# Three projections and a gate half moved to other places in TensorE's order, in a pair-staged recurrent block

## The chip, the cores and the metric

The kernel runs on one core of one Trainium2 chip. The metric is device time in microseconds (us), the median of several executions, and lower is better. A stretch of the profile below is given in us from the start of the profiled execution's span. All tensors are fp32 but for the quantised branch, whose operands are bf16 in the array.

## The reference

The input x is 16 sequences of 512 tokens with 128 features. What is computed, cut to what matters here:

```
xn  = layernorm(x)
a   = rmsnorm(xn) * norm1_w
z, xBC, dt = split(a @ in_proj.T)            # 256, 256 + 2*16, 4
u, B, C = split(silu(causal_conv4(xBC)))     # u: 256 = 4 heads x 64; B, C: 16, each normalised
for every token, head and state (16 a head): # an oscillating recurrence
    S  = 1 / (1 + dt^2 * A)
    w  = S * (w - dt * A * y + dt * B * u);  y = y + dt * w;  o = y . C
h   = xn + ((o + D * u) * silu(z)) @ out_proj.T
s   = h + (silu(hn @ gate.T) * (hn @ up.T)) @ down.T      # hn = rmsnorm(h) * norm2_w, 352 wide
g   = silu(int8-quantised xn @ weight_q.T * scales + bias)
out = x + s * g
```

## The kernel before

The 16 sequences are worked on in 8 pairs of 2 sequences (1024 tokens, 8 chunks of 128). The program has 9 stages, one for k = -1 to 7. Stage k finishes pair k, from the scores of its recurrence to its output, and does the front of pair n = k + 1 (the projections by `win`, the convolution, the angles and decays from which keys and queries come) and the first norms and front tokens of pair k + 2. Stage -1 only fills this pipeline, and stage 7 has a body of its own (`last_stage`). The stages 0 to 6 run the same list, but that stage 6 has no pair k + 2 to normalise. Stage 0 begins near 57 us; from then on a stage takes some 51.5 us; stage 2 goes from about 160 to 211 us.

There is no scheduler. Each of the five engines has its list written out by hand, in a function `stage(k, par)` of its own (TensorE's at line 726, ScalarE's at 1036, VectorE's at 1302, GpSimd's at 366, the DMA queue's on SyncE at 269), works through it strictly in that order, and waits on semaphores. So a matmul that waits holds back all that stands behind it on TensorE. PSUM is cut in five tiles that are used over and over: W0, W1, W2 (1024 columns, one half of 512 for each sequence of the pair), X and Y (512 columns).

The pieces of TensorE's list that the change touches, and who stands at their ends:
- `project_sequence(W, w, par, b)` (line 438; its matmul is recorded as L440) projects one sequence of 512 tokens by 128 columns of `win` into half b of W; `project` calls it for both halves and counts a semaphore up. The first half of the channels of u goes into W1 (semaphore `u_mm`), the first half of z into W2 (`z_mm`). `z_last` (L671) projects the rest of z, one sequence each, into X and Y, which also counts `z_mm` up.
- `keys_to_tokens(k, 1)` (L489) transposes keys into Y; `outputs_within(k, 1, 0)` (L530) is the first half of the second sequence's products within chunks: it waits for VectorE's masked scores (`gs_ready`) and for `skip_added`, as it writes W0, from which VectorE's `add_skip` (L1192) reads. `state_terms` (L515) goes into X, which VectorE's `advance_state` (L1184) scans.
- `output_projection` (L552) makes the mixer's output, VectorE's `add_mixer` (L1210) adds it into h. ScalarE's `squares` (L851), GpSimd's `factors_of_h` (L335) and VectorE's `rms_normalise_h` (L1228, into `hnx`) make the normalised h, each once per sequence.
- `normalised_to_features` (L582) transposes it into W0, one half per sequence, and ScalarE's `evacuate_hnT` (L855) copies each half to `hnT`. `gate_up_sequence(k, W, which, f, b)` (line 565, recorded as L567) is the gate (which = 0, into W0) or the up matmul (which = 1, into W2) of one third f of the 352 channels for sequence b; it is one matmul of 128 x 512. `gate_up` calls it for b = 0 and 1, waits for `hnT_ready` ahead of each of the first two, and counts `gu_mm` up after the second.

ScalarE's list in that part of a stage (the table for silu is loaded right ahead of it):

```
squares(k, 1)
last_tap(n, 0, nxt)
evacuate_hnT(k, W0[:, 0:SEQ], 0)
silu_z(n, W2)
evacuate_hnT(k, W0[:, SEQ:T], 1)
gate(0)
silu_z_last(n, 0, X[:])
silu_z_last(n, 1, Y[:])
if has_norm(k):
    normalise(k + 2, par)
```

`gate(0)` (L1062) waits for the gate matmuls of both sequences and applies silu to the whole of W0; `silu_z_last` is L977; `normalise` is eight instructions, L964. VectorE's `rms_normalise` (L1134, tile `xr`) waits for the last of these.

Of the kernel before, what the change touches and what calls it, by code (L numbers as in the profile page):

```python
# [26 lines left out]
P = 128  # L27
# [6 lines left out]
NH, DH, NS = 4, 64, 16  # L34
DI = NH * DH
# [34 lines left out]
def build(nc, x, w_in, w_rep, w_gu, w_out, w_down, w_q, cols, rows, out):  # L70
# [3 lines left out]
    with ExitStack() as ctx:  # L74
# [10 lines left out]
        win = sb("win", [P, 2 * DI + 2 * NS])  # L85
# [78 lines left out]
        W0 = ps("W0", [P, T])  # L164
        W1 = ps("W1", [P, T])
        W2 = ps("W2", [P, T])
        X = ps("X", [P, SEQ])
# [267 lines left out]
        def _(pe):  # L435
# [6 lines left out]
            def project(W, w, par, sem):  # L442
                for b in range(BP):
                    i_ = project_sequence(W, w, par, b)
                i_.then_inc(sem, 1)
# [41 lines left out]
            def keys_to_tokens(k, b):  # L487
                for j in range(CB - 1):
                    i_ = transpose(Y[:, P * j:P * j + P], ke[:, CB * b + j, :], ident)  # L489
                i_.then_inc(keT_mm, 1)  # L490
# [29 lines left out]
            def outputs_within(k, b, c_):  # L520

                if b:
                    pe.wait_ge(skip_added, 4 * k + c_ + 1)
                pe.wait_ge(gs_ready, NH * (2 * k + b) + 2 * c_ + 2)


                for j in range(CB):
                    for e in range(2):
                        hh = 2 * c_ + e
                        i_ = mm(W0[DH * e:DH * e + DH, SEQ * c_ + P * j:SEQ * c_ + P * j + P],  # L530
                                uT[:, CB * b + j, DH * hh:DH * hh + DH], gs[:, hh, P * j:P * j + P], start=(j == 0),
                                stop=(j == 0), skip_group_check=True)
                i_.then_inc(within_mm, 1)
# [44 lines left out]
            def normalised_to_features(k, W, b):  # L578

                pe.wait_ge(hn_ready, 2 * k + b + 1)  # L580
                for j in range(CB):
                    i_ = transpose(W[:, P * j:P * j + P], hn[:, CB * b + j, :], ident)  # L582
                i_.then_inc(hnT_mm, 1)
# [86 lines left out]
            def z_last(n, par, b, W):  # L670
                mm(W, win[:, P:DI], xrT[:, par, b, TAPS - 1:], start=True, stop=True).then_inc(z_mm, 1)  # L671
# [54 lines left out]
            def stage(k, par):  # L726
                n, nxt = k + 1, 1 - par
                has_n = has_next(k)
                if not has_cur(k):
                    first_stage()  # L730
                    return
                if not has_n:
                    last_stage(k, par)
                    return
                pe.wait_ge(xrT_ready, 2 * n + 2)
                if k == 0:

                    pe.wait_ge(keT_ready, 1)
                    pe.wait_ge(uT_ready, 2)
                sum_squares(n)  # L740
                scores(k, 0, 1)
                pe.wait_ge(dt_ready, n + 1)
                state_terms(k, 0)
                if k == 0:
                    pe.wait_ge(sz_ready, 3)
                reused(pe, s_ready, 2 * k)
                outputs_within(k, 0, 0)
                scores(k, 1, 0)
                outputs_within(k, 0, 1)
                scores(k, 1, 1)  # L750
                quantised_to_features(n)
                outputs_from_state(k, 0)
                pe.wait_ge(xqT_ready, n + 1)
                keys_to_tokens(k, 1)
                outputs_within(k, 1, 0)
                state_terms(k, 1)
                outputs_within(k, 1, 1)
                pe.wait_ge(keT_ready, 2 * k + 2)
                pe.wait_ge(yg_ready, 4 * k + 2)
                output_projection(k, par, 0)  # L760
                outputs_from_state(k, 1)
                pe.wait_ge(gs_ready, NH * (2 * k + 2))
                decays_to_compact(n, W2)
                project(W1, win[:, DI:DI + P], nxt, u_mm)
                pe.wait_ge(yg_ready, 4 * k + 4)
                output_projection(k, par, 1)
                pe.wait_ge(q_c, n + 1)
                project(W2, win[:, 0:P], nxt, z_mm)


                pe.wait_ge(h_ready, 2 * k + 2)
                normalised_to_features(k, W0[:, 0:SEQ], 0)
                pe.wait_ge(state, 2 * k + 2)
                z_last(n, nxt, 0, X[:])
                z_last(n, nxt, 1, Y[:])
                normalised_to_features(k, W0[:, SEQ:T], 1)


                gate_up(k, W0, 0, 0)
                pe.wait_ge(sz_ready, 3 * n + 1)  # L780
                gate_up(k, W2, 1, 0)
                pe.wait_ge(sz_ready, 3 * n + 3)
                quantised_branch(k, par, 0)
                pe.wait_ge(gsilu, 3 * k + 1)
                gate_up(k, W0, 0, 1)
                pe.wait_ge(u_conv, 6 * n + 3)
                project(W1, win[:, DI + P:2 * DI], nxt, u_mm)
                pe.wait_ge(ff_ready, 3 * k + 1)
                gate_up(k, W2, 1, 1)
                pe.wait_ge(gsilu, 3 * k + 2)  # L790
                gate_up(k, W0, 0, 2)
                quantised_branch(k, par, 1)
                pe.wait_ge(ff_ready, 3 * k + 2)
                gate_up(k, W2, 1, 2)

                pe.wait_ge(ke_ready, n + 1)
                pe.wait_ge(g_scaled, NT * (k + 1))
                keys_to_tokens(n, 0)
                if not has_next(n):
                    quantised_branch(n, nxt, 0, X)  # L800
                if has_norm(k):
                    pe.wait_ge(gsilu, 3 * k + 3)
                    front_tokens(k + 2, W0)
                pe.wait_ge(u_ready, 2 * n + 2)
                u_to_tokens(0, n, nxt, W1)
                pe.wait_ge(ff_ready, 3 * k + 3)
                u_to_tokens(1, n, nxt, W2)
                if not has_next(n):
                    pe.wait_ge(keT_ready, 2 * n + 1)
                    quantised_branch(n, nxt, 1)  # L810
                if has_norm(k):
                    pe.wait_ge(keT_ready, 2 * n + 1)
                    front_bc(k + 2, par)
                    front_dt(k + 2, par)

                parts_in_place(n)
                pe.wait_ge(uT_ready, 2 * n + 2)
                pe.wait_ge(gsilu, 3 * k + 3)
                down(k, 0)
                scores(n, 0, 0)  # L820
                down(k, 1)
# [4 lines left out]
        def _(act):  # L826
# [142 lines left out]
                A(u[:, par, c_, :], u[:, par, c_, :], ACT.Silu).then_inc(u_ready, 1)  # L969

            def silu_z(n, W):
                act.wait_ge(z_mm, 3 * n + 1)
                A(sz[:, 0, :], W[:], ACT.Silu).then_inc(sz_ready, 1)

            def silu_z_last(n, b, W):
# [534 lines left out]
```

## Time and profile before

| what | value |
|---|---|
| median of 3 executions | 461.98 us (459.15 to 462.04) |
| the profiled execution, own time | 463.16 us |
| its span (first to last instruction) | 461.4 us |
| granted TensorE clock, mean | 0.959 of full speed |
| TensorE, VectorE, ScalarE, GpSimd busy | 88%, 84%, 70%, 54% of the span |

The profiled execution's own time is 1.76 us above its span, which lies around the instructions. It is 1.18 us above the median of the three. In the rows that follow PE is TensorE's matmul, PEld its weight load, DVE VectorE, ACT ScalarE and POOL GpSimd. "idle before <-releaser" is how long an engine stood still just ahead of a group and what ended that. The starts of matmuls are recorded, while their ends are modelled and include the way through the array, so that ends of one group overlap the next. An fp32 matmul stands as two records of 512 columns (two passes), a transpose as one.

### The profile page before, as it was taken

The numbers are of one execution on the slowest core, as the hardware profiler recorded it, in microseconds if no ns is written. First come the engines' busy times: TensorE is split into PE (matmuls) and PEld (weight loads), VectorE is DVE, ScalarE is ACT, GpSimd is POOL, SyncE is SP. The second block draws the span as 40 slices with busy tenths as digits, with TensorE's granted clock in tenths as the row PEclk, the third lists the DMA queues.
The fourth block names the chain that finished last, engine by engine and source line by source line (L and its number), as shares of the span: only waits on it lengthen the run. The fifth ranks groups of instructions, "written<-read, shape, count | busy, mean of one in ns | idle before, by whom it ended". The sixth has DMA issues, their size and how long they took to land.

```text
span 461.4 us, 12042 instructions
## 1 busy us (share of the span) xinstructions
PE 406.0 (88%) x4978; PEld 262.3 (57%) x4978; DVE 386.0 (84%) x608; ACT 323.6 (70%) x623; POOL 250.0 (54%) x221
## 2 busy tenths in 40 slices
PE   8624899989999989989999989989999999979787
PEld 3212476448743776448644776458644885457645
DVE  5888769799988999799988999899988898636634
ACT  2498857896689776896689776887689777680231
POOL 5152560484838486574837485665838551748050
PEclk9956959999999999999999999999999999999799
DMA  5104300410223030410232030501140030303001
GB/s 174 46 9 104 81 3 9 93 46 25 80 56 82 2 95 9 99 40 26 81 69 69 1 96 9 117 22 50 55 91 2 1 102 17 76 1 95 1 1 45
DMA packets 34134, 24.01 MB, mean 52 GB/s; under 512 B 4640, under 2 KB 29600, under 8 KB 34080
## 3 DMA queue, kind: packets, MB, share of 16 engines
q1 hardware_dynamic: 34080, 23.25, 19.3%
q8 instruction: 39, 0.64, 0.6%
q14 instruction: 15, 0.12, 0.1%
HBM read 9.87 MB, written 4.19 MB: 30 GB/s over the span
## 4 chain that ended last, share of the span: by engine, by line
DVE 40%; PE 24%; ACT 19%; issue 12%; POOL 2%; SPq 1%; DMA 1%; DVEq 0%; ACTq 0%; POOLq 0%
PE W L590 4%; ACT xn L964 4%; PE W L502 3%; DVE gs L1174 3%; PE W L567 3%; DVE u L1192 3%; DVE xr L1134 3%; PE W L530 3%; DVE u L1163 3%; DVE th L1334 2%; DVE bst L1109 2%; DVE xscl L1140 2%; PE W L621 2%; ACT hnx L851 2%; DVE u L1202 2%
## 5 line engine op out<-in xcount | busy, mean ns | idle before, releaser
L567 PE MATMUL W<-hnT,wgu 128*128 128x512 f32 (+1 forms) x168 | 78.3, 602 | 1.3 <-DVE ff L1311 1.0
L1163 DVE SCALAR_TENSOR_TENSOR u<-W,col,u 128x1018 f32<-128x1018 f32 (+2 forms) x48 | 61.3, 1276 | 5.4 <-ACT u L893 4.5
L440 PE MATMUL W<-xrT,win 128*128 128x512 f32 x96 | 47.8, 622 | 4.2 <-DVE qm L1365 4.2
L567 PEld LDWEIGHTS W<-hnT,wgu 128*128 128x128 f32 (+1 forms) x168 | 28.2, 181 | 34.8 <-issue 27.7
L335 POOL TENSOR_TENSOR hst<-hst,mhalf 128x4 f32<-128x4 f32 x16 | 17.6, 1099 | 56.0 <-ACT hnx L851 56.0
L590 PEld LDWEIGHTS W<-wd,ff 128*128 128x128 f32 x360 | 41.4, 191 | 7.4 <-issue 6.7
L590 PE MATMUL W<-wd,ff 128*128 128x128 f32 x360 | 44.0, 278 | 1.1 <-ACT uT L845 1.1
L1174 DVE TENSOR_TENSOR gs<-W,row 128x1024 f32<-128x1024 f32 x32 | 38.7, 1212 | 5.0 <-PE W L502 5.0
L530 PE MATMUL W<-gs,uT 128*64 128x128 f32 x512 | 37.7, 293 | 4.1 <-DVE u L1192 3.7
L428 POOL TENSOR_TENSOR g<-g,hx 128x512 f32<-128x512 f32 x14 | 16.6, 1184 | 45.1 <-DVE hx L1216 45.1
L502 PE MATMUL W<-qcb,kc 32*32 32x32 f32 (+3 forms) x2048 | 36.4, 241 | 0.8 <-issue 0.6
L404 POOL TENSOR_TENSOR ke<-kc,rt 128x1024 f32<-128x1024 f32 x8 | 15.8, 1970 | 38.2 <-issue 24.9
L530 PEld LDWEIGHTS W<-gs,uT 128*64 128x64 f32 x512 | 29.7, 145 | 9.2 <-DVE u L1192 5.7
L502 PEld LDWEIGHTS W<-qcb,kc 32*32 32x32 f32 x2048 | 29.1, 106 | 8.3 <-issue 6.8
L1062 ACT ACTIVATE sg<-W 128x1024 f32<-128x1024 f32 (+1 forms) x21 | 21.4, 1018 | 15.4 <-PE W L567 10.8
L440 PEld LDWEIGHTS W<-xrT,win 128*128 128x128 f32 x96 | 17.4, 194 | 24.4 <-issue 19.4
L414 POOL TENSOR_TENSOR qcb<-q,rt 128x768 f32<-128x768 f32 (+2 forms) x24 | 30.5, 1299 | 0.6
L1192 DVE SCALAR_TENSOR_TENSOR u<-u,col,W 128x512 f32<-128x512 f32 x32 | 22.5, 740 | 5.9 <-PE W L544 5.9
L851 ACT ACTIVATE hnx<-hx 128x129 f32<-128x129 f32 x64 | 19.0, 299 | 9.5 <-DVE hx L1210 9.4
L1311 DVE TENSOR_TENSOR ff<-sg,W 128x1024 f32<-128x1024 f32 (+1 forms) x21 | 25.4, 1208 | 0.0
L1134 DVE TENSOR_TENSOR xr<-xn,st 128x1024 f32<-128x1024 f32 x8 | 16.0, 2002 | 11.1 <-ACT xn L964 10.7
L1202 DVE TENSOR_TENSOR u<-u,sz 128x512 f32<-128x512 f32 x32 | 22.6, 748 | 0.0
(183 smaller groups left out, 1015.5 us busy)
## 6 DMA issues: line engine op xcount, KB each, us to landing
xa<-in_x SPq DMA_DIRECT2D x8, 512.0 KB, 4.0
kc<-kk SPq DMA_DIRECT2D x32, 128.0 KB, 2.4
qf<-qq SPq DMA_DIRECT2D x32, 128.0 KB, 2.4
xf<-in_x SPq DMA_DIRECT2D x8, 512.0 KB, 5.5
out<-res SPq DMA_DIRECT2D x15, 256.0 KB, 3.0
rt<-rx SPq DMA_DIRECT2D x32, 24.0 KB, 1.8
row<-in_rows SPq DMA_DIRECT2D x1, 384.0 KB, 4.1
wgu<-in_w_gu SPq DMA_DIRECT2D x1, 352.0 KB, 3.5
```

What stands on the lines that cost most here:

```text
L414: TT(qc[:, :, i, SUB * (i + 1):].rearrange(blocks, t=SUB), q0b[:, :, i + 1:, :], later.unsqueeze(3).broadcast_to([P, NT, NSUB - 1 - i, SUB ...
L440: return mm(W[:, SEQ * b:SEQ * b + SEQ], w, xrT[:, par, b, TAPS - 1:], start=True, stop=True)
L502: last[e] = mm(W[s0:s0 + SUB, SEQ * e + P * j + s0:SEQ * e + P * j + P], kc[r, CB * b + j, s0:s0 + SUB], qc[r, CB * b + j, i, s0:], start= ...
L530: i_ = mm(W0[DH * e:DH * e + DH, SEQ * c_ + P * j:SEQ * c_ + P * j + P], uT[:, CB * b + j, DH * hh:DH * hh + DH], gs[:, hh, P * j:P * j + ...
L567: return mm(W[0:w, SEQ * b:SEQ * b + SEQ], wgu[:, which, P * f:P * f + w], hnT[:, SEQ * b:SEQ * b + SEQ], start=True, stop=True)
L590: i_ = mm(W0[:, P * j:P * j + P], ff[0:w, f, P * j:P * j + P], wd[0:w, f, :], start=(f == 0), stop=(f == 2))
L851: A(hnx[:, j, :], hx[:, j, :], ACT.Square, accum_out=hst[:, 0, j:j + 1]).then_inc(h_sq, 1)
L1134: V.tensor_tensor(xr[:], xn[:, par], st[:, 4, :].unsqueeze(2).broadcast_to([P, NT, P]), ALU.mult).then_inc(xr_ready, 1)
L1163: V.scalar_tensor_tensor(uv, W[:].rearrange("p (b t) -> p b t", b=BP)[:, :, 0:SEQ - sh], c(C_CW + TAPS * c_ + i), uv, ALU.mult, ALU.add).t ...
L1174: V.tensor_tensor(gs[:, 2 * c_:2 * c_ + 2, :].rearrange("p e (c t) -> p (e c) t", t=P), chunks((W1, W2)[c_][:]), mask2, ALU.mult).then_inc ...
L1192: V.scalar_tensor_tensor(u[:, par, c_, tt], u[:, par, c_, tt], c(C_D + c_), W0[:, SEQ * c_:SEQ * c_ + SEQ], ALU.mult, ALU.add).then_inc(sk ...
L1202: V.tensor_tensor(u[:, par, c_, tt], u[:, par, c_, tt], sz[:, c_, tt], ALU.mult).then_inc(yg_ready, 1)
```

## The change

Only orders on TensorE change, with the one number by which ScalarE finds the first half of z:
- The first sequence's half of the next u (`project_sequence(W1, ..., 0)`) goes from its place ahead of the second output projection to a place right ahead of `outputs_within(k, 1, 0)`. It waits for `gs_ready`, by which the scores in W1 have been read.
- The first sequence's part of the rest of z (`z_last(n, nxt, 0, X)`) goes from behind the first transposes of h to a place ahead of the second output projection. As it now counts `z_mm` up before the first half of z does, `silu_z` waits for one more for all pairs but the first.
- In the feed-forward's start, the gate matmul of the first sequence now stands between the transposes of the first and of the second sequence's h, and the up matmul of the first sequence stands ahead of the gate matmul of the second.

```diff
--- before.py
+++ after.py
@@ -752,6 +752,9 @@
                 outputs_from_state(k, 0)
                 pe.wait_ge(xqT_ready, n + 1)
                 keys_to_tokens(k, 1)
+
+                pe.wait_ge(gs_ready, NH * (2 * k + 1) + 2)
+                project_sequence(W1, win[:, DI:DI + P], nxt, 0)
                 outputs_within(k, 1, 0)
                 state_terms(k, 1)
                 outputs_within(k, 1, 1)
@@ -761,7 +764,9 @@
                 outputs_from_state(k, 1)
                 pe.wait_ge(gs_ready, NH * (2 * k + 2))
                 decays_to_compact(n, W2)
-                project(W1, win[:, DI:DI + P], nxt, u_mm)
+                project_sequence(W1, win[:, DI:DI + P], nxt, 1).then_inc(u_mm, 1)
+                pe.wait_ge(state, 2 * k + 2)
+                z_last(n, nxt, 0, X[:])
                 pe.wait_ge(yg_ready, 4 * k + 4)
                 output_projection(k, par, 1)
                 pe.wait_ge(q_c, n + 1)
@@ -770,15 +775,17 @@
 
                 pe.wait_ge(h_ready, 2 * k + 2)
                 normalised_to_features(k, W0[:, 0:SEQ], 0)
-                pe.wait_ge(state, 2 * k + 2)
-                z_last(n, nxt, 0, X[:])
                 z_last(n, nxt, 1, Y[:])
+                pe.wait_ge(hnT_ready, 2 * k + 1)
+                gate_up_sequence(k, W0, 0, 0, 0)
                 normalised_to_features(k, W0[:, SEQ:T], 1)
 
 
-                gate_up(k, W0, 0, 0)
                 pe.wait_ge(sz_ready, 3 * n + 1)
-                gate_up(k, W2, 1, 0)
+                gate_up_sequence(k, W2, 1, 0, 0)
+                pe.wait_ge(hnT_ready, 2 * k + 2)
+                gate_up_sequence(k, W0, 0, 0, 1).then_inc(gu_mm, 1)
+                gate_up_sequence(k, W2, 1, 0, 1).then_inc(gu_mm, 1)
                 pe.wait_ge(sz_ready, 3 * n + 3)
                 quantised_branch(k, par, 0)
                 pe.wait_ge(gsilu, 3 * k + 1)
@@ -969,7 +976,8 @@
                 A(u[:, par, c_, :], u[:, par, c_, :], ACT.Silu).then_inc(u_ready, 1)
 
             def silu_z(n, W):
-                act.wait_ge(z_mm, 3 * n + 1)
+
+                act.wait_ge(z_mm, 3 * n + (2 if n else 1))
                 A(sz[:, 0, :], W[:], ACT.Silu).then_inc(sz_ready, 1)
 
             def silu_z_last(n, b, W):
```

The same in the order of TensorE's instructions; `xN` counts a row's equals, and the names are those of the PSUM tile that is written and of what is read. First the place in the middle of a stage, where keys (`ke`) are transposed and the second sequence's products (`gs`, `uT`) begin; the difference between before and now:

```order
 L544 MATMUL W<-q,sbd 64x128 x12
 L489 MATMUL Y<-row,ke 128x128 x3
+L440 MATMUL W<-xrT,win 128x512
 L530 MATMUL W<-gs,uT 64x128 x8
 L515 MATMUL X<-uT,keT 32x64 x12
```

One matmul of u (two passes) now stands between the transposes of the keys and the products. Next the place ahead of the second output projection (`wo`), the difference again:

```order
 L453 MATMUL W<-bcn,selc 64x256 x4
-L440 MATMUL W<-xrT,win 128x512 x2
+L440 MATMUL W<-xrT,win 128x512
+L671 MATMUL X<-xrT,win 128x512
 L552 MATMUL W<-wo,u 128x128 x8
```

Two matmuls of the same shape stand there before and now; one of u has become one of z. Last the start of the feed-forward, with the waits, from the first transposes of h (`hnx`) to the first two gate and up matmuls (`wgu`). Before:

```order
L582 MATMUL W<-row,hnx 128x128 [waits hn_ready,h_ready]
L582 MATMUL W<-row,hnx 128x128 x3
L671 MATMUL X<-xrT,win 128x512 [waits state]
L671 MATMUL Y<-xrT,win 128x512
L582 MATMUL W<-row,hnx 128x128 [waits hn_ready]
L582 MATMUL W<-row,hnx 128x128 x3
L567 MATMUL W<-hnT,wgu 128x512 [waits hnT_ready] x2
L567 MATMUL W<-hnT,wgu 128x512 [waits sz_ready]
L567 MATMUL W<-hnT,wgu 128x512
```

The same stretch now:

```order
L582 MATMUL W<-row,hnx 128x128 [waits hn_ready,h_ready]
L582 MATMUL W<-row,hnx 128x128 x3
L671 MATMUL Y<-xrT,win 128x512
L567 MATMUL W<-hnT,wgu 128x512 [waits hnT_ready]
L582 MATMUL W<-row,hnx 128x128 [waits hn_ready]
L582 MATMUL W<-row,hnx 128x128 x3
L567 MATMUL W<-hnT,wgu 128x512 [waits sz_ready]
L567 MATMUL W<-hnT,wgu 128x512 [waits hnT_ready]
L567 MATMUL W<-hnT,wgu 128x512
```

One z matmul has left the stretch, and the first gate matmul, with its wait for the first copy of h, has gone ahead of the second transposes.

## Rows read from the trace of the kernel before

**Rows 1.** The page: busy time, share of the span, instructions of each engine.

```profile
PE 406.0 (88%) x4978; PEld 262.3 (57%) x4978; DVE 386.0 (84%) x608; ACT 323.6 (70%) x623; POOL 250.0 (54%) x221
```

**Rows 2.** Windows: us, busy of PE, PEld, DVE, ACT, POOL, granted clock, DMA.

```profile
57.00:69.00 12.00, 11.35 (x225) 8.75 (x227) 8.27 (x13) 6.33 (x11) 7.44 (x12) 0.57 0.01 3
85.00:392.00 307.00, 285.89 (x3717) 186.67 (x3716) 283.19 (x421) 241.75 (x468) 187.63 (x150) 1.00 0.21 53
```

**Rows 3.** Waits of DVE, 108 to 392: us in total, times, longest.

```profile
DVE xr L1134 <- ACT xn L964: 7.8, 5, 1.6
DVE hnx L1228 <- POOL hst L335: 6.6, 12, 0.9
```

**Rows 4.** The chain that ended last, stage 2: start, us, what.

```profile
187.60 1.83 PE W L567 x4
...
190.37 1.08 ACT sz L977 x2
191.45 1.57 ACT xn L964 x5
...
194.53 2.17 DVE xr L1134
```

**Rows 5.** Timeline, start of the feed-forward, stage 2: start, us, group [idle before].

```profile
185.86 0.57 ACT L855 ACTIVATE hnT<-W 128x512 f32<-128x512 f32 x1
186.94 0.42 PEld L582 LDWEIGHTS W<-row,hnx 128*128 128x128 f32 x4 [1.19 <-DVE hnx L1228]
187.43 3.69 PE L567 MATMUL W<-hnT,wgu 128*128 128x512 f32 x8
187.63 0.60 ACT L855 ACTIVATE hnT<-W 128x512 f32<-128x512 f32 x1 [0.28 <-PE W L582]
188.28 0.30 PEld L567 LDWEIGHTS W<-hnT,wgu 128*128 128x128 f32 x2 [0.65 <-ACT hnT L855]
188.82 0.19 PEld L567 LDWEIGHTS W<-hnT,wgu 128*128 128x128 f32 x1 [0.24 <-issue]
189.25 0.19 PEld L567 LDWEIGHTS W<-hnT,wgu 128*128 128x128 f32 x1 [0.24 <-issue]
189.45 1.02 ACT L1062 ACTIVATE sg<-W 128x1024 f32<-128x1024 f32 x1 [1.22 <-PE W L567]
```

**Rows 6.** Timeline of stage 2 about the moved u half.

```profile
170.28 0.55 PE L489 MATMUL Y<-row,ke 128*128 128x128 f32 x3 [0.27 <-ACT xqT L942]
171.86 1.09 PE L530 MATMUL W<-gs,uT 128*64 128x128 f32 x16 [1.03 <-DVE u L1192]
172.88 0.54 PE L515 MATMUL X<-uT,keT 128*32 128x64 f32 x24
...
180.41 2.05 PE L552 MATMUL W<-wo,u 128*128 128x128 f32 x16 [0.36 <-DVE u L1202]
...
173.59 0.54 DVE L1184 TENSOR_TENSOR_SCAN sbd<-rho,X 128x192 f32<-128x192 f32 x1
```

**Rows 7.** Timeline, the same place in stages 0, 1, 5 and 6.

```profile
67.71 0.90 PE L489 MATMUL Y<-row,ke 128*128 128x128 f32 x3
68.65 1.11 PE L530 MATMUL W<-gs,uT 128*64 128x128 f32 x16
...
120.52 1.09 PE L530 MATMUL W<-gs,uT 128*64 128x128 f32 x16 [0.53 <-DVE u L1192]
...
325.92 1.09 PE L530 MATMUL W<-gs,uT 128*64 128x128 f32 x16 [0.33 <-DVE u L1192]
...
375.75 0.55 PE L489 MATMUL Y<-row,ke 128*128 128x128 f32 x3 [0.27 <-ACT xqT L942]
...
376.42 1.09 PE L530 MATMUL W<-gs,uT 128*64 128x128 f32 x16
...
379.92 0.43 DVE L1331 TENSOR_SCALAR sr<-sr 128x512 f32<-128x512 f32 x1 [0.31 <-ACT sr L947]
```

**Rows 8.** Timeline of DVE in stage 6: the wait behind the feed-forward's start.

```profile
401.59 1.28 DVE L1163 SCALAR_TENSOR_TENSOR u<-W,col,u 128x1018 f32<-128x1018 f32 x1 [3.69 <-ACT u L893]
```

## The prediction

> **What bounds the kernel now.** I read the page's first part, then the granted clock by windows, the waits of VectorE, the chain that ended last, and last the timeline of one stage in the middle, stage 2, with the same place looked up in the other stages.
>
> The page has TensorE busy for 88% of the span and VectorE for 84% [rows 1]. This alone would name TensorE. The windows between 85 and 392 us (six stages) have both near 93% [rows 2], so what decides is who waits for whom. TensorE stands still in many places of a stage, and VectorE in few: in 284 us from 108 us on its two costly waits are for ScalarE's last normalised tile (7.8 us, 1.6 us in a stage) and for GpSimd's factors of h (6.6 us) [rows 3]. Between these VectorE's instructions stand end to end. A stage's time is thus VectorE's own work and those few waits. Something on TensorE counts only where it makes one of these waits longer or shorter, or makes a new one.
>
> The Trainium skill, Perfetto Trace Analysis, section Identifying the Most-Contended Engine, says that occupancy is a fair measure for VectorE while matmul busy time is a poor one for TensorE. By the rows on the waits the trace agrees: the engine with the lower busy share is the one that stands still least.
>
> The wait of 1.6 us has its cause in the chain of stage 2: the four gate and up matmuls from 187.60, then ScalarE's `silu_z_last` at 190.37, the eight `normalise` from 191.45, then VectorE's `xr` at 194.53 [rows 4]. The timeline shows what stands ahead: the second transposes of h load their first weights at 186.94, as VectorE's normalised h comes out; ScalarE's second copy begins at 187.63, after a wait of 0.28; it ends at 187.63 + 0.60 = 188.23; the second gate matmul loads its weights at 188.28; ScalarE's silu of the gate begins at 189.45, after a wait of 1.22 [rows 5]. From there ScalarE has no gap up to the last normalised tile (189.45 + 1.02, then 190.37, 191.45 and so on to 194.5), and VectorE is waiting at its end. So each 0.1 us by which this gate silu is late is 0.1 us on the stage.
>
> **Part 1: the first gate half ahead of the second transposes.** Price of one matmul of 128 x 512: two passes that follow each other by 189.25 - 188.82 = 0.43 us, so 0.86 us of TensorE. The pass begins 0.11 after its first weights: the load at 188.82 begins as the first pass from 188.39 ends, and that pass's weights were begun at 188.28 [rows 5].
>
> Before, the first gate matmul ran from 187.43 to 188.29, in the shadow of ScalarE's second copy, which ended at 188.23. It cost nothing. Now it waits for the first copy only. That copy ends at 185.86 + 0.57 = 186.43 [rows 5], and nothing in the change makes it earlier, as ScalarE reaches it after `squares` and `last_tap`, back to back. So the matmul loads at 186.48 (0.05 after the copy, as at 188.28 after 188.23), runs from 186.59 and frees TensorE at 187.45. The second transposes could have begun at 186.94 + 0.11 = 187.05. They are put off by 0.40 us. What follows moves with them:
> - the second copy begins at 188.03 and ends at 188.63;
> - the transposes take 187.43 - 187.05 = 0.38, then the up half of the first sequence 0.86: TensorE is free for the second gate half at 187.45 + 0.38 + 0.86 = 188.69, just as the copy is there (188.68);
> - the gate silu begins at 189.85 in place of 189.45.
>
> The first z matmul, which left this stretch, doesn't help: the matmul into Y is done 0.86 us sooner, at about 185.6, but TensorE then waits for the copy until 186.48. TensorE's four gate and up matmuls end about 0.4 us sooner than before, yet the next in its list waits for `silu_z_last`, which is behind the gate silu. So I take 0.40 us for each of the stages 0 to 6, which all have this part of the list: 7 x 0.40 = 2.8 us. In stage 6 there is no `normalise`; there VectorE waits 3.69 us for ScalarE's `last_tap` [rows 8], which comes by the quantised branch, the second gate and the second u projection on TensorE, all behind the same silu, so the 0.40 counts there as well. Bounds: 0 where the gate half ran wholly in the gap ahead of the transposes; 0.86 where none of it did. The value is computed from starts on rows, so I stay at 0.40.
>
> **Part 2: the first u half ahead of the second sequence's products.** It takes 0.86 us on TensorE. In stage 2 TensorE waits 1.03 us there for VectorE's `add_skip` [rows 6], so it costs nothing. The wait isn't as long everywhere: 0.53 us in stage 1, 0.33 in stage 5, and in stages 0 and 6 only what lies between the end of one group and the start of the next (67.71 + 0.90 to 68.65; 375.75 + 0.55 to 376.42), 0.04 and 0.12 us [rows 7]. The products are then late by 0.86 less these: 0.82, 0.33, 0.53 and 0.74 us in stages 0, 1, 5 and 6, together 2.4 us. The modelled end of a transpose includes its way through the array, which the next matmul need not wait for (the gate matmul at 187.43 starts 0.17 ahead of the transposes' modelled end), so each is too high by some 0.15: 1.8 us. VectorE needs the result through `state_terms`, which ends at 172.88 + 0.54 = 173.42, when VectorE comes to it at 173.59 [rows 6]: a margin of 0.17 in each stage, which leaves 1.8 - 0.7 = 1.1 us. Right behind it VectorE waits for ScalarE's arctangent (0.31 us in stage 6 [rows 7], alike in 0, some 0.1 in 5), which hides a good part again. I take 0.3 us for all stages, with bounds of 0 and 1.1 us.
>
> **Part 3: the first z matmul ahead of the second output projection.** It takes the place of the u half that has left, with the same 0.86 us. The projection begins at 180.41 after a wait of 0.36 us for VectorE in both cases [rows 6]. The state it waits for is long there. If that cover were gone, VectorE's `add_mixer` would move by what is over; I take 0, bounds -0.1 and 0.1 a stage. `silu_z` waits for the same matmuls of the first half of z, which end where they did: 0.
>
> **Sum.** 2.8 + 0.3 + 0 = 3.1 us. On the profiled execution's own 463.16 us (span 461.4) this gives 466.3 us; that execution was 1.2 us above the median. On the median of 461.98 it gives 465.1 us, which I forecast: 0.7% slower, and under the 1% (4.6 us) that a measurement of this kernel can about tell from no change.
>
> **The rivals.**
> - A, the lateness isn't passed on, about 462.3 us. Some slack between the gate silu and the last normalised tile swallows the 0.40, or the first copy comes sooner by it, and only the 0.3 of part 2 is left. For it: the gap of ScalarE ahead of its second copy is only 0.28, and a shift there is small. Against it: ScalarE's queue has no gap from 189.45 to 194.5, and VectorE is standing at its end [rows 3, 4].
> - B, TensorE sets the end, 456.0 us. Then work moved into its waits comes off: 7 x 0.86 = 6.0 us for the u half. For it: 88% busy [rows 1], and the chain runs over TensorE in places. Against it: the waits filled are waits for VectorE [rows 6], which doesn't start sooner for it. In a sentence apart: the Trainium skill, Perfetto Trace Analysis, section Optimization Strategies, wants the matmul engine kept as highly used as possible; by that rule this rival would come true, and the trace speaks against it here.
> - C, the other side: slower by well over 1%, 468.9 us. The gate half waits until the transposes could run and puts them off by its whole length: 7 x 0.86 = 6.0 us, with 0.9 for part 2 nearly uncovered. It decides as soon as the first copy ends 0.46 us later than now, beyond 186.89 in stage 2, or where ScalarE takes the copy behind other work. For it: the copy is the third in a row that VectorE's sums release, and small delays add up; against it: that row stands the same in the stages that I looked at.
> - That the clock changes: the granted clock is 0.57 between 57 and 69 us and 1.00 from 85 to 392 [rows 2]. A filled wait can't raise it where it is full; only the end of the slow stretch in stage 0 may fall a little otherwise, some tenths of a us either way, which is in the range.
>
> **How the numbers follow.** The forecast has 0.60, A 0.17, B 0.07, C 0.16. The forecast's own range is 463.4 to 466.8 (0.25 to 0.5 in a stage, 0 to 1.1 for part 2, and the scatter of the runs). The range that is to hold 8 in 10 takes in A and the lower part of C: 461.6 to 468.2. Faster by over 1% is B less its edge: 0.05. Slower by over 1%, beyond 466.6, is most of C and the forecast's upper edge: 0.18. The rest, 0.77, is within 1%.
>
> **What would show it.** In the changed profile, stage 2 by its like places: the first gate matmul's weights loaded some 0.45 us ahead of where the second transposes began; these 0.4 later against VectorE's normalised h; ScalarE's gap ahead of the second copy 0.7 in place of 0.28, and ahead of the gate silu about 1.2 as before; VectorE's wait ahead of `xr` 1.95 in place of 1.56; the period of a stage 0.4 longer. The wait ahead of the second sequence's products gone, with a u matmul in it, and no gain on VectorE. The prediction is wrong if the wait ahead of `xr` hasn't grown, if the first copy comes at another time against `squares`, or if VectorE shows a new wait ahead of `advance_state` of over 0.5 us in most stages.

## The result

The changed kernel takes 463.52 us (median of 19 executions, 461.56 to 467.29), the kernel before, run in turn with it, 462.04 us (median of 19, 458.5 to 464.07). The medians differ by 1.48 us and the means (464.34 and 461.70) by 2.64. The ratio that is estimated from all the executions is 1.0063, with a 95% interval of 1.0036 to 1.009: 0.6% slower, about 2.9 us, clear of noise and under 1%. It isn't the quotient of the two medians, here or in the experiments, since the executions of one kernel spread over some 6 us. The forecast was 465.1 us, or 0.7%: 1.6 us above the measured median, and near the measured ratio. The profiled execution took 466.34 us with a span of 464.6 us, 3.2 us more than the span before.

### The profile after

First VectorE's waits in the changed kernel, 108 to 392 us: total, times, longest.

```profile
DVE xr L1142 <- ACT xn L971: 10.1, 5, 2.0
DVE hnx L1236 <- POOL hst L335: 5.7, 11, 0.9
DVE hx L1218 <- PE W L552: 2.1, 6, 0.4
DVE u L1171 <- ACT u L900: 1.7, 4, 0.8
...
DVE sbd L1192 <- PE X L515: 0.5, 1, 0.5
```

The wait ahead of `xr` has grown from 1.56 to 2.0 us each time (7.8 to 10.1 us in five [rows 3]; the lines of the program have moved by 8), the wait for GpSimd's factors is as long each time as before, and one wait that stood there once before, that of the second convolution for ScalarE's last tap (u L1171), now stands there four times. The last line is new: VectorE's scan of the state waits 0.5 us for TensorE in stage 6, the kind of wait that part 2 of the prediction worked out. TensorE's waits in the same stretch:

```profile
PE Y L561 <- ACT sz L985: 6.2, 5, 1.2
...
PE W L567 <- ACT hnT L862: 3.9, 5, 0.8
...
PE W L530 <- DVE u L1200: 0.8, 4, 0.2
```

The wait ahead of the second sequence's products, 1.03 us in stage 2 before [rows 6], is down to 0.2: the u half stands in it. Two others have grown for it: a new one of 0.8 us for the first copy of h ahead of the gate half, and the one for z's silu, 1.2 us in place of 0.4. TensorE stands still elsewhere.

The timeline of stage 2 at the start of the feed-forward, which answers to [rows 5]:

```profile
186.96 0.58 ACT L862 ACTIVATE hnT<-W 128x512 f32<-128x512 f32 x1
187.59 0.30 PEld L567 LDWEIGHTS W<-hnT,wgu 128*128 128x128 f32 x2 [1.61 <-ACT hnT L862]
188.55 0.60 PE L582 MATMUL W<-row,hnx 128*128 128x128 f32 x4
188.99 2.83 PE L567 MATMUL W<-hnT,wgu 128*128 128x512 f32 x6
189.19 0.60 ACT L862 ACTIVATE hnT<-W 128x512 f32<-128x512 f32 x1 [0.75 <-PE W L582]
189.84 0.30 PEld L567 LDWEIGHTS W<-hnT,wgu 128*128 128x128 f32 x2 [0.65 <-ACT hnT L862]
191.00 1.02 ACT L1070 ACTIVATE sg<-W 128x1024 f32<-128x1024 f32 x1 [1.22 <-PE W L567]
```

It reads as the prediction drew it. The first copy ends at 187.54, the gate half loads at 187.59, the second transposes wait for it until 188.55, and ScalarE's second copy waits 0.75 us in place of 0.28. From the first copy's start to the gate silu it is 4.04 us now and was 189.45 - 185.86 = 3.59: 0.45 us later. Its own wait of 1.22 us is the same, as it is a wait for a whole chain that has moved.

What followed in VectorE's list is the surprise. VectorE at `xr`, and GpSimd's first product beside it, in stage 2 and 3:

```profile
196.09 2.02 DVE L1142 TENSOR_TENSOR xr<-xn,st 128x1024 f32<-128x1024 f32 x1 [2.02 <-ACT xn L971]
198.22 1.28 DVE L1171 SCALAR_TENSOR_TENSOR u<-W,col,u 128x1018 f32<-128x1018 f32 x1
...
249.88 1.28 DVE L1171 SCALAR_TENSOR_TENSOR u<-W,col,u 128x1018 f32<-128x1018 f32 x1 [0.82 <-ACT u L900]
...
195.54 4.08 POOL L414 TENSOR_TENSOR qcb<-q,rt 128x768 f32<-128x768 f32 x3
```

The wait ahead of `xr` is 0.46 us longer, but `xr` itself is 0.50 us shorter: 2.02 us, where the kernel before has 2.52 (its row stands with e7). The second convolution now waits for something else, ScalarE's last tap. So in these two stages `xr` no longer says when the second convolution starts.

**How much, stage by stage.** I take the distance from the second normalised h of stage 0 (VectorE, tile `hnx`) to that of stage 6. In this stretch TensorE's clock is full in each kernel, so that the scatter of the clock, described at the end, is not in it. Before it goes from 83.47 to 391.12, now from 83.91 to 393.52:

```profile
83.91:393.52 309.61, 286.13 (x3720) 186.62 (x3720) 281.27 (x420) 242.09 (x469) 187.65 (x150) 1.00 0.21 53
```

309.61 against 307.65 us: 1.96 us in six stages, 0.33 in each on average, of the 0.45 by which the gate silu is late. It isn't even. From one stage's second normalised h to the next one's it is, in us:

| from stage | 0 to 1 | 1 to 2 | 2 to 3 | 3 to 4 | 4 to 5 | 5 to 6 |
|---|---|---|---|---|---|---|
| before | 51.40 | 51.32 | 51.56 | 51.22 | 51.48 | 50.67 |
| now | 51.68 | 51.70 | 51.66 | 51.67 | 51.67 | 51.23 |

Now five stages are alike, and before they are not. In stage 3 of the kernel before `xr` ends early (10.04 us behind the second normalised h, where it is 10.63 to 10.86 in the others), and the second convolution already waits 0.44 us for the last tap; there the whole 0.45 is passed on. In the others a late `xr` made the stage longer before the change, most in stage 2, where the difference is only 0.10. From stage 4 to 5, 0.19 us of the 51.48 lie behind VectorE's next normalised tile and have nothing to do with `xr`. From 5 to 6 the 0.56 is 0.38 up to VectorE's next normalised tile (363.51 before, 365.73 now) and 0.18 from there to stage 6's second normalised h (27.61 before, 27.79 now), the stretch with the new wait for the state's matmuls.

Stage 6 has the whole lateness, 0.5 us, behind its second normalised h: there VectorE's wait for the last tap is 4.20 us after 3.69 [rows 8]. Together some 2.5 us. Of the rest of the 3.2 us between the two spans, 0.33 us are there at 68 us, before anything that the change touches, and some 0.3 us come in stage 7, whose list is the same in both. The granted clock falls in stage 7 in both kernels, at different places (between 427 and 439 us it is 0.72 before and 0.86 now), so these 0.3 us can't be put down to the change.

### The profile page after: what moved, and what is told of

It reads as the page before. It is cut to its first block, busy times and chain, and to the rows that moved or that the text cites. A ratio compares the mean times of both kernels' runs of the same rounds, so it can differ in the third digit from the quotient of the medians.

```text
span 464.6 us, 12042 instructions
## 1 busy us (share of the span) xinstructions
PE 405.7 (87%) x4978; PEld 261.7 (56%) x4978; DVE 383.5 (83%) x608; ACT 323.5 (70%) x623; POOL 250.0 (54%) x221
## 4 chain that ended last, share of the span: by engine, by line
DVE 37%; ACT 24%; PE 23%; issue 13%; POOL 1%; DMA 1%; DVEq 0%; ACTq 0%; POOLq 0%
PE W L567 5%; ACT xn L971 4%; ACT hnx L858 4%; ACT u L900 4%; DVE gs L1182 3%; PE W L590 3%; DVE u L1200 3%; PE W L530 3%; DVE xscl L1148 2%; DVE bst L1117 2%; PE W L502 2%; PE W L621 2%; DVE th L1342 2%; DVE bc L1260 2%; DVE u L1210 2%
## 5 line engine op out<-in xcount | busy, mean ns | idle before, releaser
L567 PE MATMUL W<-hnT,wgu 128*128 128x512 f32 (+1 forms) x168 | 80.1, 606 | 6.0 <-ACT hnT L862 5.4
L1171 DVE SCALAR_TENSOR_TENSOR u<-W,col,u 128x1018 f32<-128x1018 f32 (+2 forms) x48 | 61.4, 1278 | 7.6 <-ACT u L900 6.6
L440 PE MATMUL W<-xrT,win 128*128 128x512 f32 x96 | 48.9, 623 | 4.2 <-DVE qm L1373 4.2
L530 PE MATMUL W<-gs,uT 128*64 128x128 f32 x512 | 36.7, 288 | 0.9 <-DVE u L1200 0.8
L502 PE MATMUL W<-qcb,kc 32*32 32x128 f32 (+3 forms) x2048 | 35.8, 241 | 0.0
L530 PEld LDWEIGHTS W<-gs,uT 128*64 128x64 f32 x512 | 28.7, 141 | 9.5 <-DVE u L1200 6.4
L1142 DVE TENSOR_TENSOR xr<-xn,st 128x1024 f32<-128x1024 f32 x8 | 13.1, 1639 | 13.9 <-ACT xn L971 13.4
L341 POOL TENSOR_TENSOR g<-g,row 128x1024 f32<-128x1024 f32 x7 | 16.6, 2364 | 12.8 <-ACT g L871 12.8
```

What stands on the lines that cost most here:

```text
L440: return mm(W[:, SEQ * b:SEQ * b + SEQ], w, xrT[:, par, b, TAPS - 1:], start=True, stop=True)
L502: last[e] = mm(W[s0:s0 + SUB, SEQ * e + P * j + s0:SEQ * e + P * j + P], kc[r, CB * b + j, s0:s0 + SUB], qc[r, CB * b + j, i, s0:], start= ...
L567: return mm(W[0:w, SEQ * b:SEQ * b + SEQ], wgu[:, which, P * f:P * f + w], hnT[:, SEQ * b:SEQ * b + SEQ], start=True, stop=True)
L1171: V.scalar_tensor_tensor(uv, W[:].rearrange("p (b t) -> p b t", b=BP)[:, :, 0:SEQ - sh], c(C_CW + TAPS * c_ + i), uv, ALU.mult, ALU.add).t ...
```

## The experiments

Theory G: the gate half puts off the second transposes, and all the loss is there. Its rivals: the moves of u and z cost it, TensorE sets the end, or the lateness is swallowed. Theory P came after the result: `xr` ends when GpSimd lets it. "Distance" is the measure of above, from one profile each; kernels that should be alike in it differ by up to 0.7 us (307.00 to 307.71).

### e1: the gate half alone

```diff
+                pe.wait_ge(hnT_ready, 2 * k + 1)
+                gate_up_sequence(k, W0, 0, 0, 0)
                 normalised_to_features(k, W0[:, SEQ:T], 1)
-                gate_up(k, W0, 0, 0)
                 pe.wait_ge(sz_ready, 3 * n + 1)
-                gate_up(k, W2, 1, 0)
+                gate_up_sequence(k, W2, 1, 0, 0)
+                pe.wait_ge(hnT_ready, 2 * k + 2)
+                gate_up_sequence(k, W0, 0, 0, 1).then_inc(gu_mm, 1)
+                gate_up_sequence(k, W2, 1, 0, 1).then_inc(gu_mm, 1)
```

> The kernel before with the gate and up halves in the new order alone; the u half and the z matmul stay in their old places. Theory G (the gate half puts off the second transposes): the whole of the change's loss is here, +2.4 us (0.5%), ScalarE's gap ahead of its second copy of h 0.7 us in place of 0.28, VectorE's wait ahead of xr 2.0 us in place of 1.56. Rival M (the moves of u and z cost it): no change, within 0.5 us, and the wait ahead of xr 1.56.

Measured: ratio 1.0056, interval 1.002 to 1.0092. Distance 390.52 - 81.03 = 309.49 us, 1.84 more than before. VectorE's waits between 85 and 390 us:

```profile
DVE xr L1138 <- ACT xn L968: 12.2, 6, 2.0
DVE hnx L1232 <- POOL hst L335: 5.7, 11, 0.9
```

Six waits of 2.0 us, as in the changed kernel. All of the loss but some 0.1 us is in this part.

### e2: everything but the gate half

```diff
-                pe.wait_ge(hnT_ready, 2 * k + 1)
-                gate_up_sequence(k, W0, 0, 0, 0)
                 normalised_to_features(k, W0[:, SEQ:T], 1)
+                gate_up(k, W0, 0, 0)
                 pe.wait_ge(sz_ready, 3 * n + 1)
-                gate_up_sequence(k, W2, 1, 0, 0)
-                pe.wait_ge(hnT_ready, 2 * k + 2)
-                gate_up_sequence(k, W0, 0, 0, 1).then_inc(gu_mm, 1)
-                gate_up_sequence(k, W2, 1, 0, 1).then_inc(gu_mm, 1)
+                gate_up(k, W2, 1, 0)
```

> The changed kernel with the gate and up matmuls back in their old order; the u half and the z matmul stay moved. Theory G: +0.3 us or nothing that can be measured, the wait ahead of xr back at 1.56 us, a new wait of 0.5 us of VectorE for the state's matmuls in stages 0 and 6 only. Rival M: +2.4 us or more, as the changed kernel.

Measured: ratio 1.0003, interval 0.997 to 1.0036. Distance 387.60 - 79.89 = 307.71 us, 0.06 above the kernel before. The waits:

```profile
DVE xr L1138 <- ACT xn L967: 9.4, 6, 1.6
...
DVE sbd L1188 <- PE X L515: 1.1, 2, 0.6
```

The wait ahead of `xr` is back. The new wait for the state's matmuls (`sbd`) is there with 0.5 us, though in this stretch it stands in stages 2 and 6, not in 6 alone (stage 0's lies ahead of it). It doesn't show in the total. In single stages it does: from stage 1 to 2 it is 51.93 us in place of 51.32, where TensorE's state terms took 0.90 us in place of 0.54 right ahead of the wait, and from 5 to 6 0.16 more than before. What makes the sum equal is that `xr` isn't held up in stages 0 and 2 here (1.22 and 1.24 us), which gives back 0.52, and that the stray 0.19 us from stage 4 to 5 aren't there. So the equal distance is in part luck; the wait ahead of `xr` of 1.57 us in every stage is what puts rival M out.

### e3 and e9: the u half alone

```diff
                 keys_to_tokens(k, 1)
+                pe.wait_ge(gs_ready, NH * (2 * k + 1) + 2)
+                project_sequence(W1, win[:, DI:DI + P], nxt, 0)
                 outputs_within(k, 1, 0)
...
-                project(W1, win[:, DI:DI + P], nxt, u_mm)
+                project_sequence(W1, win[:, DI:DI + P], nxt, 1).then_inc(u_mm, 1)
```

> The kernel before with the first u half ahead of the second sequence's products, nothing else. Theory G: +0.3 us, waits of about 0.5 us ahead of the second state scan in stages 0 and 6, and TensorE's wait ahead of the second output projection longer by 0.86 us, since no z matmul fills the place. A rival by which TensorE sets the end: -2 us or more.

Measured: ratio 1.0042, interval 1.0009 to 1.0074, which is more than was expected, with a distance of 391.65 - 84.00 = 307.65 us, which is no difference at all. VectorE waits for the state's matmuls by 1.04 us in stage 0 and 0.54 us in stage 6, and TensorE waits up to 1.2 us ahead of the output projections, where it was 0.36 in stage 2. As time and trace disagreed, it was run again:

> The kernel of e3 once more, as its time (+0.42%) was above its trace (no difference from stage 0 to stage 6). Theory K (the difference came from how often the slow stretch of TensorE's clock near 60 us was met): the ratio is within 0.3% of 1 this time, or the profiled distance between the second normalised h of stage 0 and of stage 6 is 307.6 to 308.0 us again. Rival (the u half costs 2 us by itself): +0.4% again, and that distance up by 2 us.

Measured: ratio 0.9989, interval 0.9959 to 1.0019; distance 391.39 - 84.09 = 307.30 us. The second time doesn't bear out the first, and both traces have no loss. From stage 0 to 6 the u half alone leaves nothing in the sum, and 0.2 us in the part from 5 to 6 (27.83 in e3 where it was 27.61); up to 1 us ahead of them, in stage 0, stays possible. A part of the first 0.42% was chance in the clock: in e3 7 of 12 executions had a mean granted clock of 0.960 or less, against 6 of 29 of the kernel before beside it, and in e9 it was 4 of 12 against 12 of 23. With the clock taken out by a straight line of time against mean clock, an estimate from these same executions, the u half alone costs about 1 us both times (1.3 and 0.8), which agrees with the late state terms in stage 0 and stage 6. It wasn't tested further.

### e4: the gate half twice

```diff
                 gate_up_sequence(k, W0, 0, 0, 0)
+                gate_up_sequence(k, W0, 0, 0, 0)
```

> The changed kernel with the first gate half computed twice in its new place (the same product written again). It doubles the suspected cost. Theory G: another 0.86 us in each of 7 stages at the gate silu, so the gate silu comes 1.3 us later than in the kernel before and the total is +8 to +9 us (1.8 to 2.0%) against it. A rival by which the lateness is swallowed behind it (ScalarE or xr have slack): the total stays under +5 us.

Measured: ratio 1.0175, interval 1.0128 to 1.0223; distance 395.49 - 80.29 = 315.20 us. Stage 2 of its timeline:

```profile
187.78 0.60 PE L582 MATMUL W<-row,hnx 128*128 128x128 f32 x4
...
188.41 0.60 ACT L863 ACTIVATE hnT<-W 128x512 f32<-128x512 f32 x1 [1.60 <-PE W L582]
...
190.23 1.02 ACT L1071 ACTIVATE sg<-W 128x1024 f32<-128x1024 f32 x1 [1.22 <-PE W L567]
```

ScalarE's gap ahead of the second copy goes 0.28, 0.75, 1.60 us with none, one and two gate halves ahead of the transposes: the first half costs 0.47 us, what the gap ahead of the transposes doesn't hold, the second all of its 0.86. The distance goes 307.65, 309.61, 315.20: the first half costs 0.33 us in a stage on average, the second 0.93. The total, 1.75% or 8.0 us, is what theory G said. What swallows a part of the first doesn't swallow the second. The rival by which the lateness is swallowed holds for 0.1 us in a stage and no more.

### e7: GpSimd's products only after `xr`

```diff
                     reused(pool, g_mm, 2 * NH * n)
+                    if has_cur(k) and has_norm(k):
+                        pool.wait_ge(xr_ready, k + 3)
                     for i in range(NSUB - 1):
```

> The kernel before with one wait more on GpSimd: its three products for the later queries (L414) start when VectorE's xr is done, in stages 0 to 5. It separates xr from GpSimd's work. Theory P (xr ends at fixed times after the start of those three, 1.00, 2.57 or 3.58 us, since VectorE's instruction stands still while GpSimd's runs): xr takes 1.2 to 1.3 us in place of 2.3 to 2.5, the second convolution starts with ScalarE's last tap some 0.3 us sooner, total -1 to -2 us. Rival (xr's length comes from its own operands or from DMA): xr keeps 2.3 us, and the total is 0 or a little up.

The rows that made theory P, from the kernel before and this one. GpSimd's products and `xr` before, in stage 2 and 3 (the rows of 194.49 and 246.79 are the first product alone), from the two engines' timelines:

```profile
194.49 1.49 POOL L414 TENSOR_TENSOR qcb<-q,rt 128x768 f32<-128x768 f32 x1
194.53 2.52 DVE L1134 TENSOR_TENSOR xr<-xn,st 128x1024 f32<-128x1024 f32 x1 [1.56 <-ACT xn L964]
...
244.80 1.91 POOL L409 TENSOR_TENSOR q<-qf,rt 128x1024 f32<-128x1024 f32 x1 [1.70 <-DMA qf<-qq]
246.09 1.70 DVE L1134 TENSOR_TENSOR xr<-xn,st 128x1024 f32<-128x1024 f32 x1 [1.57 <-ACT xn L964]
246.79 2.35 POOL L414 TENSOR_TENSOR qcb<-q,rt 128x768 f32<-128x768 f32 x1
```

In stage 2 `xr` begins 0.04 us behind GpSimd's product, which ends at 195.98; `xr` ends at 197.05, 1.07 us later. In stage 3 it begins within another of GpSimd's instructions, which ends at 246.71, and ends at 247.79, 1.08 us later; GpSimd's next product then takes 2.35 us in place of 1.49. In the changed kernel's stage 2 the product runs from 195.54 to some 197.03 and `xr` ends at 198.11, again 1.08 later. So its end doesn't hang on its start. Measured in e7:

```profile
191.56 1.23 DVE L1136 TENSOR_TENSOR xr<-xn,st 128x1024 f32<-128x1024 f32 x1 [1.57 <-ACT xn L966]
192.96 3.10 POOL L416 TENSOR_TENSOR qcb<-q,rt 128x768 f32<-128x768 f32 x3 [1.52 <-DVE xr L1136]
193.70 1.28 DVE L1165 SCALAR_TENSOR_TENSOR u<-W,col,u 128x1018 f32<-128x1018 f32 x1 [0.91 <-ACT u L895]
```

`xr` takes 1.23 us in place of 2.52, the three products 3.10 in place of 4.08. Theory P holds: each of the two engines stood still for the other's instruction. The Trainium skill, SBUF — State Buffer, section Who interferes with whom, says that a VectorE instruction with two SBUF inputs contends with a GpSimd instruction that reads SBUF, and that the order of issue decides who blocks. The trace agrees: the full length of 1.49 us of GpSimd's product stood ahead of 1.07 us of `xr` in stage 2, and where `xr` came first, in stage 3, the product was the longer one.

But the time hardly moves: ratio 0.9972, interval 0.9941 to 1.0004, distance 387.81 - 80.46 = 307.35 us, 0.3 less than before, which is within the scatter of this measure. The second convolution waits 0.91 us for the last tap instead. The blocked `xr` cost 0.3 us in a stage at the most.

### e5, e6 and e8: the silus of z ahead of the gate silu

```diff
-                gate(0)
                 silu_z_last(n, 0, X[:])
                 silu_z_last(n, 1, Y[:])
+                gate(0)
```

e5 is the kernel before with this edit on ScalarE:

> The kernel before with one edit on ScalarE: silu of the two last parts of z ahead of gate(0), in place of behind it. In the kernel before, ScalarE stands still 1.22 us ahead of the gate silu and the two pieces take 0.96 us. Theory G (the chain gate silu, z silus, normalise, xr, second convolution sets the stage): normalise ends 0.9 us sooner in stages 0 to 5, the wait ahead of xr falls from 1.56 to about 0.6 us, the total is -4 to -6 us (-0.9 to -1.3%). Rival (VectorE's own work or TensorE sets the stage, the wait ahead of xr is given back later): within 1 us.

Measured: a median of 455.15 us against 461.74 of the kernel before beside it, ratio 0.9872, interval 0.982 to 0.9924. Distance 384.47 - 80.93 = 303.54 us, 4.1 less. VectorE and then ScalarE in stage 2:

```profile
189.66 1.70 DVE L1134 TENSOR_TENSOR xr<-xn,st 128x1024 f32<-128x1024 f32 x1 [0.60 <-ACT xn L964]
192.19 1.28 DVE L1163 SCALAR_TENSOR_TENSOR u<-W,col,u 128x1018 f32<-128x1018 f32 x1 [0.84 <-ACT u L893]
...
184.21 0.59 ACT L977 ACTIVATE sz<-X 128x512 f32<-128x512 f32 x1
184.68 0.60 ACT L977 ACTIVATE sz<-Y 128x512 f32<-128x512 f32 x1
185.52 1.02 ACT L1062 ACTIVATE sg<-W 128x1024 f32<-128x1024 f32 x1 [0.24 <-PE W L567]
...
190.96 1.21 ACT L893 ACTIVATE u<-W,col 128x1024 f32<-128x1024 f32 x1 [0.42 <-PE W L440]
```

The silus of z fill the gap ahead of the gate silu (0.24 in place of 1.22), and the wait ahead of `xr` is 0.60 in place of 1.56, as expected. The distance fell by 0.7 us in a stage, not 0.96: the last tap now waits 0.42 us for TensorE's u projection.

e6 is the changed kernel with the same edit:

> The same edit on the changed kernel. Theory G: the gate silu is 0.45 us later than in e5 and normalise with it, so this kernel is 0.3 to 0.45 us a stage slower than e5 (+2 to +3 us against it), -2 to -3.5 us against the kernel before. Rival: the two z silus were what the gate half delayed, and the two kernels are now equal.

Measured: ratio 0.9873, interval 0.9822 to 0.9925; distance 384.80 - 80.93 = 303.87 us. Theory G's +2 to +3 us against e5 is a miss: the two are equal within the noise (0.3 us in the distance). The rival has the right number, though not the right reason. ScalarE in stage 2 of e6:

```profile
186.03 1.02 ACT L1070 ACTIVATE sg<-W 128x1024 f32<-128x1024 f32 x1 [0.24 <-PE W L567]
...
190.94 1.19 ACT L900 ACTIVATE u<-W,col 128x1024 f32<-128x1024 f32 x1
```

The gate silu is still later than in e5, 3.71 us behind the second normalised h's start (182.32) against 3.25, so the gate half does there what it did. But the last tap starts at 190.94 - 182.32 = 8.62 us against 190.96 - 182.27 = 8.69: in e5 it waited 0.42 us for TensorE, and that gap takes the 0.46 (read from the two traces, not tested by itself). The price of the gate half is a price at this place only while ScalarE's chain ends last there.

e8 has the wait of e7 too:

> e5 and e7 together. Theories G and P: xr starts 0.9 us sooner and takes 1.2 us unless it meets GpSimd's products ahead of the three; the last tap is 0.9 us sooner, total -5 to -7 us. If the two gains were the same one, the total is that of e5.

Measured: ratio 0.9873, interval 0.9827 to 0.9919, distance 384.11 - 80.72 = 303.39 us. No more than e5. `xr` takes 1.68 us or more here, as it now meets GpSimd's product ahead of the three, the case that the expectation excepted, so the two gains weren't fully joined. But the second convolution waits for the last tap in five of six stages, 0.50 to 0.85 us, and there a shorter `xr` would give nothing. The versions that beat both kernels are e5, e6 and e8, alike at -1.3%; e5 is the simplest.

### e10: the z matmul alone

```diff
                 project(W1, win[:, DI:DI + P], nxt, u_mm)
+                pe.wait_ge(state, 2 * k + 2)
+                z_last(n, nxt, 0, X[:])
...
-                pe.wait_ge(state, 2 * k + 2)
-                z_last(n, nxt, 0, X[:])
...
-                act.wait_ge(z_mm, 3 * n + 1)
+                act.wait_ge(z_mm, 3 * n + (2 if n else 1))
```

> The kernel before with the first z matmul ahead of the second output projection and nothing else; there are then three matmuls of this shape in that place, 2.6 us, of which the last 0.5 us lie past the time when VectorE's gated outputs are there. Theory: the projection starts 0.5 us late, VectorE's wait ahead of add_mixer grows from 0.35 to 0.85 us, and the total is +3 to +3.5 us (0.7%). Rival (the u half's leaving isn't needed, slack hides it): within 1 us.

Measured: ratio 1.0009, interval 0.9976 to 1.0042, distance 388.07 - 81.07 = 307.00 us. A miss: the rival came true. The wait ahead of the second `add_mixer` grew from 0.35 to 0.58 us only:

```profile
180.15 0.69 DVE L1211 TENSOR_TENSOR hx<-W,xn 128x512 f32<-128x512 f32 x1 [0.58 <-PE W L552]
180.81 0.69 DVE L1229 TENSOR_TENSOR hnx<-hx,hst 128x512 f32<-128x512 f32 x1
183.62 0.69 DVE L1229 TENSOR_TENSOR hnx<-hx,hst 128x512 f32<-128x512 f32 x1 [0.90 <-POOL hst L335]
```

It takes the place of the wait of 0.20 us for GpSimd behind it, and the next wait of 0.90 is as it was. The second squares on ScalarE, which that wait is for, follow the load of a table, and before the change began only after it (the load ends at 183.57 in stage 2, `add_mixer` at 183.19). So up to 0.4 us there costs nothing, and even with the u half left in place the z matmul is free.

## Why the prediction was right, and where it was off

The sign, the place and the size of the total were right: 0.7% forecast, 0.6% measured by the ratio (0.3% by the medians alone), and e1 and e2 put nearly all of it on the gate half. By its steps:

- **What bounds the kernel.** The chain from the gate silu through z's silus and the normalised tiles was the right one, but for its last link, `xr`: e5 shortened it and gained 1.3%, e4 lengthened it and lost 1.7%. The sentence "each 0.1 us by which this gate silu is late is 0.1 us on the stage" failed. Of 0.45 us late 0.33 were passed on in stages 0 to 5 on average, for two reasons that the trace before already held: `xr` was blocked by GpSimd and ended at the same time whether it began sooner or later, and the second convolution had its real limit up to 0.3 us ahead, in ScalarE's last tap. Against that limit the whole 0.45 counts: the last tap lets the second convolution start 10.47 us behind the second normalised h before and 10.93 now. The path runs from the gate silu along ScalarE's own list (z's silus, `normalise`, the second gate silu, the last tap), not over `xr`. The timeline before shows `xr` with 1.70 us in one stage and 2.52 in another; the prediction didn't ask why.
- **Part 1**, 0.40 us in a stage at the gate silu: 0.45 measured. The second transposes of the kernel before began with their first weights at 186.94, not 0.11 later, and took 0.66 us in place of the 0.60 that they take now; that leaves the 0.05. The two errors, too little at the silu and too much passed on, nearly cancel: 6 x 0.33 + 0.5 = 2.5 us against 2.8. That is luck.
- **Part 2**, 0.3 us with 0 and 1.1 as bounds: the new waits ahead of the state's scan are there with 0.49 us in stage 0 and 0.50 in stage 6, where part 2's own numbers give 0.50 and 0.42. In stage 6 they leave 0.18 us (27.79 for 27.61, in e2 as in the changed kernel); what stage 0 adds lies in the stretch of the slow clock and stays open. The term was right within its bounds, and its total is too small for the ratio of e2 to show.
- **Part 3**, 0: right, and with more room than the prediction gave it (e10).
- **The rivals.** B, TensorE sets the end, is out by e2: filling its wait of 1 us gave nothing, and work on ScalarE's order alone gave 1.3% (e5). C, at 6 us and more, didn't come, as the first copy kept its place. A had a grain of truth: some of the lateness is swallowed, about a quarter in stages 0 to 5 on average, and in e6, where another chain ends last, all of it.

The prediction named what would show it: the gap ahead of the second copy 0.7 (0.75 seen), the wait ahead of `xr` 1.95 (2.02), the period of a stage 0.4 longer (0.33 on average, 0.10 to 0.56).

## What to carry to other kernels

Work put into an engine's gap is free only if it fits between the time when its own operand is there (187.54, not when the engine goes idle) and the time when the next link of the path is due; the gate half fitted by half and cost the other half. Look for the gap on the engine that the path runs through: ScalarE stood still 1.2 us ahead of the gate silu with 1 us of ready work behind it, and swapping the two gained 1.3%. And where one instruction's length differs from stage to stage, find out what it stands still for, since a shift ahead of it isn't passed on one to one.

## What the runs showed of the hardware

- An `xr` on VectorE (two SBUF inputs, 128 x 1024, fp32) takes 1.23 us when GpSimd stands still (e7), and up to 2.52 us in the kernel before, 2.91 in e8, when GpSimd's `tensor_tensor` began ahead of it; where it is held up so, it ends 1.06 to 1.10 us after the end of GpSimd's instruction. It works both ways: GpSimd's product of 1.49 us took 2.35 when `xr` came first.
- The executions of the kernel before differ by up to 5.6 us (458.5 to 464.07), and the granted TensorE clock goes with it: in the changed kernel the executions with a mean clock of 0.970 took 461.56 to 462.21 us, those with 0.956 took 467.02 to 467.29. It falls in two places. Between 57 and 69 us, in a stretch whose list is the same up to its end, it was 0.57 in the kernel before, and in other kernels' profiles 0.86 and 1.00:

```profile
57.00:69.00 12.00, 10.86 (x277) 8.94 (x278) 10.99 (x18) 8.74 (x14) 7.23 (x12) 0.86 0.01 3
```

(Here e1.) The second normalised h of stage 0 came at 83.5 to 84.1 us with the slow stretch (before, after, e3, e9) and at 79.9 to 80.5 with the clock at 1.00 (e2, e4, e7): between the levels of 1.2 and 2.4 GHz the start is worth 3.0 to 3.6 us against the kernel before. The other place is behind the second normalised h of stage 6; in the kernel before and in e1:

```profile
392.00:450.00 58.00, 49.53 (x592) 33.63 (x592) 31.29 (x34) 23.93 (x55) 29.66 (x20) 0.94 0.14 36
392.00:450.00 58.00, 48.48 (x597) 31.46 (x596) 31.55 (x35) 24.83 (x56) 29.70 (x20) 1.00 0.13 33
```

From the second normalised h of stage 6 to the end of the span it took 70.3 us at 0.94 and 68.1 at 1.00, although e1 has 0.5 us more to do there. A full clock at the start doesn't make a fast execution: e7 had it, took 72.1 us for that last part, and its 461.67 us were above its median of 460.85. So each of the two places is worth about as much as the whole effect studied here. A single span can't tell kernels like these apart, while a distance within the stages of full clock can.
